# A fused norm, recurrence and ternary feed-forward kernel: the first tile's keep, beta sums and low halves made in other ways and on other engines

### What is the reference?

```
def _L0_attn_ref(X, Wa, ba, Wb, bb, Wc, bc, gamma, beta, h0):
    mu = jnp.mean(X, axis=-1, keepdims=True)
    var = jnp.mean(jnp.square(X - mu), axis=-1, keepdims=True)
    Z = (X - mu) * jax.lax.rsqrt(var + LN_EPS) * gamma + beta
    A = jax.nn.sigmoid(jnp.einsum('bld,ed->ble', Z, Wa) + ba)
    P = jnp.cumprod(A, axis=1)
    Bx = jnp.einsum('bld,ed->ble', Z, Wb) + bb
    S = jnp.cumsum(Bx / (P + SCAN_EPS), axis=1)
    h = P * (h0[:, None, :] + S)
    C = jnp.einsum('bld,ed->ble', Z, Wc) + bc
    return C * h + X

def _L0_ffn_ref(x, W1, b1, W2, b2):
    h = jnp.einsum('bsd,fd->bsf', x, _ternary(W1)) + b1
    h = jax.nn.gelu(h, approximate=False)
    out = jnp.einsum('bsf,df->bsd', h, _ternary(W2)) + b2
    return out

xn = _layernorm(x, axis=-1)
x = x + _L0_attn_ref(xn, ...) + _L0_ffn_ref(xn, ...)
```

### What does the change do?

In the first tile `keep` is made from half a tangent: ScalarE computes tanh(x / 2) of the logarithm between the first two Gelus (`balance`), and GpSimd halves it and adds a half (`keep_of`); the logarithms themselves stay. The products of the weights with beta, before made by VectorE and summed by TensorE against a column of ones, are now multiplied and summed along rows by VectorE alone (`sum_beta`), from beta broadcast to all partitions. The first tile's low halves go from GpSimd to VectorE (`low_gelu`), and the second tile's `xn` goes from VectorE to GpSimd (`first_norm`). Around these the order of the first tile changes: W1 is loaded behind Wb and Wc, its magnitudes are summed later, the gate's projections make all high passes before the low ones, the gates come in halves, the first up product waits for one half of the turned W1 and makes its passes with high rows first, and the PSUM slots for turned weights and gates are other ones.

```diff
@@ sync
+            sp.dma_start(beta_rows[:], beta.rearrange("(a d) -> a d", a=1).broadcast_to([P, D])).then_inc(beta_loaded, 16)
             for i, w in ((1, Wb), (2, Wc)):
                 sp.dma_start(w_proj[:, i * KB:(i + 1) * KB, :],
                              w.rearrange("(k p) d -> p k d", p=P)).then_inc(proj_loaded[i], 16)
+            sp.dma_start(w1_rows.rearrange("p (f d) -> p f d", d=D),
+                         W1.rearrange("(f p) d -> p f d", p=P)).then_inc(w1_loaded, 16)
...
@@ gpsimd
+            def first_norm(t):
+
+                pool.wait_ge(rsqrts_done, t + 2)
+                pool.wait_ge(moments_done, 4 * t + 8)
+                if t == 1:
+                    pool.wait_ge(x_turned, 2)
                 for s in range(SUBS):
-                    nc.gpsimd.tensor_scalar(xn[:, s, :], tile_rows(0, s, 1), minus_mean[:, 0, s:s + 1],
-                                            rsqrts[:, 0, 0, s:s + 1], ALU.add, ALU.mult).then_inc(xn_done, 1)
+                    nc.gpsimd.tensor_scalar(xn[:, s, :], tile_rows(t, s, 1), minus_mean[:, t, s:s + 1],
+                                            rsqrts[:, t, 0, s:s + 1], ALU.add, ALU.mult).then_inc(xn_done, 1)
+
+            def keep_of(e):
+
+                pool.wait_ge(balance_done, e + 1)
+                nc.gpsimd.tensor_scalar(keep[:, e, :], keep[:, e, :], 0.5, 0.5, ALU.mult, ALU.add).then_inc(keep_done, 1)
...
-            first_norm_first()
+            first_norm(0)
             ternary(0, w1_rows, w1_tern, w1_rounded, w1_ternary)
             ternary(1, w2_rows, w2_tern, w2_rounded, w2_ternary)
+            keep_of(0)
             norm_rsqrts(1, slice(0, SUBS), 12)
+            keep_of(1)
             second_norm(1)
+            first_norm(1)
+            residuals(0)
             for t in range(TILES):
-                for f in range(FB):
-                    low_gelu(t, f)
-                if t == 0:
-                    residuals(0)
+                if t >= 1:
+                    for f in range(FB):
+                        low_gelu(t, f)
...
@@ scalar
             act.wait_ge(gamma_ready, 1)
-            high_weights(slot[0], 0, KB, 1)
+            high_weights(turned_first, 0, KB, 1)
             high_first(0, z_turned, slot[2], z_hi[0], z_hi_first)
+            high_weights(turned_rest, KB, NPROJ, 2)
+            high_first(1, z_turned, slot[3], z_hi[0], z_hi_first)
             magnitude_sums(0, w1_rows, magnitudes, w1_loaded)
-            high_first(1, z_turned, slot[3], z_hi[0], z_hi_first)
-            for k in range(KB):
-                half = slice(k * FF, (k + 1) * FF)
-                magnitude_sums(1 + k, w2_rows[:, half], magnitudes[:, half], w2_loaded[k])
-            high_weights(slot[2], KB, NPROJ, 2)
...
+            def balance(e):
+
+                act.wait_ge(log_done, e + 1)
+                nc.scalar.activation(keep[:, e, :], keep[:, e, :], ACT.Tanh, scale=0.5).then_inc(balance_done, 1)
...
-            act.wait_ge(bias_ready, 1)
-            gates(0)
+            first_gates()
             high_first(0, x_turned, x_turn_slot[0], x_hi, x_hi_first)
-            log(0, 0)
+            for k in range(KB):
+                half = slice(k * FF, (k + 1) * FF)
+                magnitude_sums(1 + k, w2_rows[:, half], magnitudes[:, half], w2_loaded[k])
             high_first(1, x_turned, x_turn_slot[1], x_hi, x_hi_first)
-            log(0, 1)
-            keeps(0)
+            for e in range(KB):
+                log(0, e)
...
-                    if f >= 1:
+                    if t == 0 and f < KB:
+                        balance(f)
+                    elif t == 0 and f < G_BUFFERS:
+
+                        g_high(t, f - KB)
+                        if f == G_BUFFERS - 1:
+                            g_high(t, f - 1)
+                    elif f >= 1:
                         g_high(t, f - 1)
-                    if t + 1 < TILES and f == (3 if t == 0 else 1):
+                    if t + 1 < TILES and f == (5 if t == 0 else 1):
                         high_z(t + 1)
...
@@ tensor
             pe.wait_ge(proj_lo, KB)
             pe.wait_ge(par_ready, 1)
             pe.wait_ge(z_hi_first, 1)
             project_gates_half(0)
-
-            pe.wait_ge(bias_ready, 1)
-            average_magnitude(0, 1, slot[1][:, HALF:HALF + 1])
-            turn_weights(slot[2], 1, 3)
             pe.wait_ge(z_hi_first, 2)
-            pe.wait_ge(mean_floored, 1)
             project_gates_half(1)
             pe.wait_ge(xn_done, HSUBS)
-            pe.wait_ge(z_lo_first, 2)
+
+            pe.wait_ge(mean_floored, 1)
             turn_half(0, xn, x_turn_slot[0], x_turned)
-            pe.wait_ge(gate_done, 1)
+            pe.wait_ge(xn_done, SUBS)
+            pe.wait_ge(first_gate_done, KB)
+            pe.wait_ge(proj_lo, 2 * KB)
+            turn_half(1, xn, x_turn_slot[1], x_turned)
+            pe.wait_ge(gate_done, KB)
+            project(0, in_slot, KB).then_inc(in_summed, 1)
             average_magnitude(1, 1 + KB, slot[0][:, HALF:HALF + 1])
-            pe.wait_ge(proj_lo, 2 * KB)
-            pe.wait_ge(beta_weighted, 2 * KB)
-            project(0, in_slot, KB).then_inc(in_summed, 1)
-            pe.wait_ge(gate_done, 2)
-            pe.wait_ge(xn_done, SUBS)
-            turn_half(1, xn, x_turn_slot[1], x_turned)
-            pe.wait_ge(mean_floored, 2)
-            sum_beta(slot[0][:, HALF + KB:HALF + NPROJ], KB, NPROJ)
...
             def up(t, f):
                 if f < 2:
                     if t == 0:
-                        pe.wait_ge(w1_turned, 32)
-                        pe.wait_ge(x_lo_first, 2)
+                        pe.wait_ge(w1_turned[0], 16)
+                        pe.wait_ge(x_hi_first, 2)
                         if f == 0:
 
                             pe.wait_ge(decay_done, KB)
-                            pe.wait_ge(bias_ready, 2)
+                            pe.wait_ge(mean_floored, 2)
+                        else:
+                            pe.wait_ge(x_lo_first, 2)
...
-                    if f == (4 if t == 0 else 5):
+                    if f == 5:
                         project_in(t, 1)
@@ vector
+            def low_gelu(f):
+
+                dve.wait_ge(g_hi_done, f + 1)
+                if f < 2:
+
+                    dve.wait_ge(w1_turned[f], 16)
+                if f == 6:
+                    dve.wait_ge(w2_turned, 16 * KB)
+                nc.vector.tensor_tensor(g_lo[:, f, :], gelu[:, f % G_BUFFERS, :], g_hi[:, f, :],
+                                        ALU.subtract).then_inc(g_lo_done, 1)
...
+            def sum_beta(j0, j1):
+
+                for j in range(j0, j1):
+                    if j % KB == 0:
+                        dve.wait_ge(proj_loaded[j // KB], 16)
+                    nc.vector.scalar_tensor_tensor(w_beta[:, j, :], w_proj[:, j, :], 1.0, beta_rows[:], ALU.mult, ALU.mult,
+                                                   accum_out=beta_sums[:, j:j + 1]).then_inc(beta_summed, 1)
...
-                if t + 1 < TILES:
+                if t == 0:
+                    for f in range(3):
+                        low_gelu(f)
+                elif t + 1 < TILES:
                     first_norm(t + 1)
                 if t >= 1:
                     term(t, 0)
                     advance(t, 0)
                     read(t, 0)
-                if t + 1 < TILES:
-                    low_z(t + 1)
+                    if t + 1 < TILES:
+                        low_z(t + 1)
                 term(t, 1)
                 advance(t, 1)
                 read(t, 1)
+                if t == 0:
+                    low_z(1)
+                    for f in range(3, FB):
+                        low_gelu(f)
                 if t + 2 < TILES:
                     statistics(t + 2)
```

More of the change, by code:

```diff
@@ L103, in build @@
         gamma_scaled = sb("gamma_scaled", [P, KB])
-        ones = sb("ones", [P, 1])
+        beta_rows = sb("beta_rows", [P, D])
+        beta_sums = sb("beta_sums", [P, NPROJ])
         abs_sums = sb("abs_sums", [P, 1 + KB])
@@ L157, in build @@
         w1_ternary = sem("w1_ternary")
-        w1_turned = sem("w1_turned")
+        w1_turned = [sem(f"w1_turned{h}") for h in range(2)]
         w2_rounded = sem("w2_rounded")
@@ L186, in build @@
         x_lo_turned = sem("x_lo_turned")
+        first_gate_summed = sem("first_gate_summed")
+        first_gate_done = sem("first_gate_done")
         gate_summed = sem("gate_summed")
@@ L194, in build @@
         read_summed = sem("read_summed")
+        balance_done = sem("balance_done")
         term_done = sem("term_done")
@@ L218, in block_sums, with first_gate, zero_column @@
             return slot[2][:, 0:D] if last_block(t, s) else pair_sums(s // 2)[:, s % 2 * D:(s % 2 + 1) * D]
-        def gate_slot(t, e):
-            return slot[e] if t == 0 else slot[2 + e]
+        def first_gate(h, e):
+            return slot[e][:, 0:HALF] if h == 0 else slot[2][:, e * HALF:(e + 1) * HALF]
+        def zero_column(t):
```

(108 more changed lines are left out.)

59 lines of the change are left out of this document (25 added, 34 removed).

### What does the profiler show before the change?

The page is one execution under the profiler, slowest core; times in us unless marked ns, Lnnn a source line. Parts: engine busy times, 40 slices in busy tenths (PEclk is TensorE's granted clock), DMA queues, the critical chain, the costliest instruction groups (busy, mean ns, idle before and its releaser), DMA issues.

```text
span 203.9 us, 3151 instructions
## 1 busy us (share of the span) xinstructions
PE 196.8 (97%) x1232; PEld 123.4 (61%) x1232; DVE 134.4 (66%) x184; ACT 139.8 (69%) x133; POOL 137.3 (67%) x131
## 2 busy tenths in 40 slices
PE   5699999999999999999999999999999999999994
PEld 4485664445858844444689744444689744446994
DVE  3886999999999587779996446867172225281023
ACT  2149999996967979956947579948978057729100
POOL 1647998999999899793989815674980035655600
PEclk9999999999999999999999999999999999999999
DMA  6996279550555414051631315053801300000014
GB/s 178 275 334 196 51 188 211 171 101 2 113 99 103 154 51 93 13 103 26 117 66 51 103 56 103 0 103 59 150 0 51 130 28 0 0 0 3 0 60 146
DMA packets 39961, 18.81 MB, mean 92 GB/s; under 512 B 29686, under 2 KB 39692, under 8 KB 39948
## 3 DMA queue, kind: packets, MB, share of 16 engines
q1 hardware_dynamic: 39904, 18.62, 36.7%
q10 hardware_dynamic: 44, 0.01, 0.0%
HBM read 7.09 MB, written 4.19 MB: 55 GB/s over the span
## 4 chain that ended last, share of the span: by engine, by line
PE 73%; POOL 8%; ACT 6%; DVE 6%; DMA 2%; issue 2%; SPq 1%; ACTq 0%; POOLq 0%
PE slot L663 25%; PE slot L563 23%; PE slot L649 19%; POOL g_lo L373 4%; PE slot L656 3%; ACT g_hi L478 2%; DMA gelu<-in_L_attn_Wa_dram 2%; DVE keep L838 2%; POOL zn L330 2%; ACT g_lo L426 2%; PE slot L584 2%; POOL rsqrts L317 1%; DVE bn L734 1%; ACT gelu L498 1%; SPq L235 1%
## 5 line engine op out<-in xcount | busy, mean ns | idle before, releaser
L373 POOL TENSOR_TENSOR g_lo<-gelu,g_hi 128x1024 f16<-128x1024 f32 x32 | 73.3, 2314 | 40.9 <-ACT g_hi L478 40.8
L498 ACT ACTIVATE gelu<-slot,par 128x1024 f32<-128x1024 f32 x32 | 35.6, 1113 | 29.6 <-PE slot L649 29.5
L649 PE MATMUL slot<-x_hi,w1T 128*128 128x512 f16 x128 | 38.1, 379 | 0.0
L649 PE MATMUL slot<-x_lo,w1T 128*128 128x512 f16 x128 | 38.1, 379 | 0.0
L663 PE MATMUL slot<-w2T,g_lo 128*128 128x256 f16 x256 | 33.2, 273 | 0.0
L478 ACT CAST g_hi<-gelu 128x1024 f16<-128x1024 f32 x32 | 32.8, 1040 | 0.0
L663 PE MATMUL slot<-w2T,g_hi 128*128 128x256 f16 x256 | 28.9, 273 | 0.5 <-ACT g_hi L478 0.5
L877 DVE TENSOR_TENSOR rows<-slot,rows 128x512 f32<-128x512 f32 x15 | 10.3, 690 | 28.5 <-PE slot L656 27.0
L663 PEld LDWEIGHTS slot<-w2T,g_hi 128*128 128x128 f16 x256 | 24.9, 98 | 4.7 <-ACT g_hi L478 1.1
L663 PEld LDWEIGHTS slot<-w2T,g_lo 128*128 128x128 f16 x256 | 25.0, 98 | 2.8
L563 PE MATMUL slot<-z_hi,w_hi 128*128 128x512 f16 x88 | 22.6, 379 | 0.1
(11 more groups left out here) (91 smaller groups left out, 255.9 us busy)
## 6 DMA issues: line engine op xcount, KB each, us to landing
out_dram<-rows SPq DMA_DIRECT2D x15, 256.0 KB, 2.1
rows<-in_L_attn_X_dram SPq DMA_DIRECT2D x3, 1024.0 KB, 6.4
rows<-in_L_attn_X_dram SPq DMA_DIRECT2D x4, 256.0 KB, 3.5
g_hi<-in_L_ffn_W_dram SPq DMA_DIRECT2D x1, 1024.0 KB, 6.5
gate<-in_L_ffn_W_dram SPq DMA_DIRECT2D x2, 512.0 KB, 7.9
gelu<-in_L_attn_Wa_dram SPq DMA_DIRECT2D x1, 256.0 KB, 4.8
gelu<-in_L_attn_Wb_dram SPq DMA_DIRECT2D x1, 256.0 KB, 6.8
gelu<-in_L_attn_Wc_dram SPq DMA_DIRECT2D x1, 256.0 KB, 6.9
```

The lines of the kernel that those rows point to most:

```text
L373: nc.gpsimd.tensor_tensor(g_lo[:, f, :], gelu[:, f % G_BUFFERS, :], g_hi[:, f, :], ALU.subtract).then_inc(g_lo_done, 1)
L498: nc.scalar.activation(gelu[:, f % G_BUFFERS, :], slot[f % 2][:], ACT.Gelu, bias=par[:, B1 + f:B1 + f + 1], scale=1.0 / ROW_SCALE).then_in ...
L649: mm = nc.tensor.matmul(dst[:, c], w1T[:, f, k, :], xs[:, half_subs(half), k, :], start=(k == 0 and n == 0), stop=(k == KB - 1 and n == 1))
```

### How fast was the old version?

| | before |
|---|---|
| median of 3 runs | 205.21 us (204.47 to 205.67) |
| the profiled execution, its own time | 205.98 us |
| its span in the profile | 203.9 us |
| TensorE matmul busy | 196.8 us (97%) |
| VectorE busy | 134.4 us (66%) |
| ScalarE busy | 139.8 us (69%) |
| GpSimd busy | 137.3 us (67%) |
| granted TensorE clock | 1.0 throughout |

### What was expected?

The prediction took the first tile as the bound, with TensorE nearly unbroken after 52.80 us. The last high half comes 2 us earlier and 1.6 us of that reach the end: 203.6 us, range 201.5 to 206.2.

### Did it help?

New time over old: 1.032, so slower.

The changed kernel takes 211.62 us (median of 4 runs, 210.97 to 212.47) against 205.44 us before: a ratio of 1.032 (95% interval 1.027 to 1.038), slower by 6.2 us. The profiled execution of the changed kernel took 212.47 us, the longest of the four; its span is 210.7 us. These are lines of its page.

What follows compares the result with a forecast made beforehand.

Steps and rivals of the forecast that it cites:

- The first Gelu 3 us earlier, near 29.5 us: First tile, ScalarE: with a shortened start, the first Gelu runs near 29.5 us instead of 32.61, 3 us earlier.
- The second half of the gates, expected 2 us earlier: First tile's start: the gates were expected some 2 us earlier, the scale of W1 no earlier.
- The last high half 2 us earlier, near 50.8 us: First tile, ScalarE: two tangents added, no waiting for GpSimd; last high half near 50.8 us, 2 us earlier.
- VectorE's low halves ready near 57 us, the scans and the first two sums over near 68.7 us: First tile, VectorE, likely case: low halves ready before TensorE wants them near 60 us; scans and sums end near 68.7.
- 1.6 us reach the end: Whole kernel, likely case: 1.6 of the 2 us gained in the first tile reach the end, giving 203.6 us.
- From 52.80 us on TensorE has no break, so the end moves with the start of the second tile: From 52.80 us the chain is TensorE nearly unbroken, so the end moves with the second tile's start, 70.82 us.
- The strongest way to the other side: low halves of 2 us each, the second tile near 73 us: First tile, VectorE: slow low halves and `keep` 2 us later, second tile near 73 us, time 207.4 us; slower 0.20.

### Why was the forecast wrong?

**The main cause.** One VectorE pass in the second tile, the low half of the third tile's normed rows `z`, took 10.10 us in place of 3.43. It reads two SBUF operands, and GpSimd, which was making five low halves of the Gelu's output without a pause (81.97 to 92.46 us), kept it out until it stopped; the pass ended 2.2 us later, at 94.64. Its rows, turned (transposed) by a transfer, landed at 99.1 us. TensorE, which wanted them at 95.1 us, stood idle for 4.1 us, and its granted clock was then about half for 5.0 us of matmuls that take 2.6. That is 6.5 of the 6.8 us by which the span grew. With a pause of GpSimd after two of these low halves, and nothing else altered, the changed kernel took 204.45 us and the pass 3.85 us; with the pause after four, 206.31 us and 8.00 us. In the kernel before, in the changed one and with either pause the pass ended 2.1 to 2.2 us after GpSimd stopped.

**How the change brought it on.** Before, GpSimd began these low halves at 79.20 us, caught up with ScalarE after three of them and stood idle for 1.29 us; in that gap the pass came in. After the change it began at 81.97 us and found each next one ready. It was late because its root for the third tile's norms (1 over the square root of the variances) waited for moments (means and variances) that VectorE makes behind two scans, 2.8 us later than before (root at 69.62 us, before 66.84). Some of these 2.8 us are not the change's: in the profiled execution the granted clock was 0.50 from 12.0 to 15.2 us, and with a pause after two or after four low halves, where it stayed at 1.0, the root came at 68.41 and 68.06 us and the low halves began at 80.78 and 80.42. But TensorE comes earlier by as much there. From its start of the second tile to GpSimd's first low half it is 8.38 us before, 10.86 after the change, and 10.88 and 10.86 with the pauses; VectorE asks for the pass 13.4 us after that start in all four. So against TensorE GpSimd is 2.5 us late by the change alone. The link from the moments was tried: with the moments ahead of the scans the changed kernel took 204.4 us and the pass 3.31 us. The links ahead of it are read from the trace and not tried: the scans began at 64.28 us in place of 61.49, as the gates' sigmoids came at 63.00 in place of 59.53, as ScalarE cast the second tile's `xn` at 57.70 in place of 52.64, as GpSimd, eight norms in 11.41 us beside VectorE's low halves, ended them at 57.66. With the low halves of the first tile and these norms put back on their old engines the time was 206.73 us (ratio 1.011, 1.002 to 1.020), the pass 3.54 us and GpSimd's first low half 8.48 us behind TensorE's start: the exchange of engines is the part of the change that made GpSimd late. Which of the two exchanges does it was not tried.

Point by point:

- *The first Gelu 3 us earlier, near 29.5 us.* Right: 30.44 us in the profiled execution, 2.2 us earlier than 32.61, and 28.66 to 29.19 us in three traces of the same first tile in which the clock did not fall. The tangents took 1.05 us each and needed no table load between the Gelus. The second half of the gates, expected 2 us earlier, ended at 21.55 us (before 22.33), and at 19.78 to 20.31 us in those three. The kernel before varied as well: 31.00 and 32.40 us for the first Gelu in two further traces of its first tile.
- *The last high half 2 us earlier, near 50.8 us.* About twice too much: TensorE had it at 53.10 us, 0.3 us later than before, and at 51.54 to 51.89 us where the clock did not fall, 0.9 to 1.3 us earlier than 52.80. The forecast had contention lengthen VectorE's low halves; they took 1.21 us each (the median), and it was GpSimd's norms that waited, one of them from 39.97 to 43.60 us through three low halves in a row. ScalarE needed those norms in its order and stood idle for 3.10 us ahead of the seventh Gelu.
- *VectorE's low halves ready near 57 us, the scans and the first two sums over near 68.7 us.* The first is right: 56.70 us. The second is 2 us short: the scans alone ended at 68.74 us, the first two sums at 70.72. TensorE didn't wait for the sums.
- *1.6 us reach the end.* Not shown: with the loss taken away, by a pause after two low halves or by earlier moments, the ratio to the kernel before is 0.996 (0.992 to 1.000) and 0.998 (0.995 to 1.002), a gain of 0.2 to 1 us that is hardly clear of noise.
- *From 52.80 us on TensorE has no break, so the end moves with the start of the second tile.* This is the step that failed: it put the waits behind the first tile at nothing. The second tile started 0.3 us later and the third 6.8 us later. An unbroken chain on TensorE shows that its operands came in time before, not by how much. In the kernel before the pass ended at 87.65 us; with some 4.4 us for the turn (4.48 and 4.27 us in two runs) that is a margin of about 2.8 us before 94.83 us, when TensorE wanted the rows. The pass's own spread in the trace of before (2.91 to 4.21 us, where the same form took 2.28 at best) told that it waits for something.
- *The strongest way to the other side: low halves of 2 us each, the second tile near 73 us.* The right sign, by a way that didn't happen: the low halves took 1.21 us each and the second tile started at 71.11 us.

**The port.** The Trainium skill, SBUF — State Buffer, section "Who interferes with whom", states that a VectorE instruction with two SBUF inputs contends with a GpSimd instruction that reads SBUF, as an exclusive lock, while one with at most one SBUF input outside the two-port modes doesn't. The trace agrees as to which instructions wait: beside GpSimd's low halves a sum with one operand in PSUM took 1.28 us, and the pass with two SBUF operands took 10.10. The same page of the Trainium skill, section "Summary: rules for kernel authors", states that the second to issue blocks until the first has finished. Here the pass started at 84.52 us and was kept out past the end of the running low half, at 86.2 us, through three more. The measurement decides: an engine that goes on without a gap can hold the other out for the whole streak.

**What stays open.** In the kernel before, with GpSimd idle for 3.44 us ahead of five low halves, the pass came during the first of them and got in behind it, 2.76 us in all; with GpSimd kept busy up to them by spare work, the pass came during the second and took 7.42 us, until GpSimd met a gap of 0.29 us. Neither the idle spell nor the place in the streak can decide alone: in the first tile of the kernel before, a pass of the same form came 0.1 us into the fourth of eight low halves, with no idle spell ahead of them, and got in behind it, 4.21 us in all, while the fifth low half took 4.18. There VectorE had been asking beside each of the three low halves before. What decides is not shown.

### What carries over to other kernels?

Before work is moved between VectorE and GpSimd, look one stage further, for VectorE passes with two SBUF operands that run beside GpSimd, and for the margin with which their results reach TensorE; a chain that lies wholly on TensorE hides both. A GpSimd that starts later can lose the idle gaps in which VectorE got in, and such a gap can be worth more than it costs: a wait of 2.29 us put into GpSimd took some 7 us off the changed kernel. A pass that must get in is best asked for while GpSimd waits for data, or secured with a wait of GpSimd on its result.

### What was not expected of the hardware?

- VectorE and GpSimd each kept the other out for several instructions: a GpSimd norm of 0.55 us took 3.63 us through three VectorE low halves, and a VectorE pass of 2.2 us took 10.10 us through four GpSimd low halves.
- In a wait of 4.1 us TensorE's granted clock fell to half, 1.2 GHz (0.50 from 97.5 us), and the matmuls behind it ran at that level for 5.0 us; after a wait of 1.6 us at the same place (the pause after four) the clock stayed at 1.0.
- In the same execution the clock was also 0.50 from 12.0 to 15.2 us, behind two waits of TensorE of 0.9 and 1.0 us; with waits of 0.9 and 1.1 us there, in the kernel with the pause after two, it stayed at 1.0. What told them apart is open.
- The tangent between two Gelus needed no table load, where the change from logarithm to Gelu took one of 1.28 us.
